# Retention in groups of 64 rows, the way into the feed-forward part reordered, and part of the first pair's preparation moved beside its retention

### What does this kernel compute?

```python
x = x + tanh(g_xattn[0]) * retention(layernorm(x), ctx, ctx)
x = x + tanh(g_ffn[0]) * ffn(layernorm(x))

def retention(Q, K, V):                 # q, k: rotated per head, scaled by position
    scores = einsum('bhsd,bhtd->bhst', q, k) * D   # D: gamma_h ** (s - t) for s >= t, else 0
    return einsum('bhst,bhtd->bhsd', scores, v)

def ffn(h):
    for blk in range(3):
        y = qlora_linear(h, 2 * blk)               # x @ dequant(q, scale).T + bias + (x @ la.T) @ lb.T
        y = gelu(layernorm(y) * gamma[blk] + beta[blk])
        h = qlora_linear(y, 2 * blk + 1) + h
    return h
```

### What does the change do?

- Scores are made per unit by eight matmuls, each on 64 of the 128 contraction rows: the keys are kept with the other head of a pair zeroed, and the queries spread over two positions instead of eight. Two matmuls on the two row groups write two banks. ACT makes three copies per transposed unit instead of two.
- The state is kept as 64 by 64 blocks, and each chunk has its own buffer. The unit's output is formed feature by token, copied by ACT, and transposed by two PE transposes.
- The first half of the next part's features (slot 0's transposes) go to banks 0 and 1 and are issued in the last unit; the last unit's transposes come after the first tile of the first linear layer.
- For the first pair, retention waits for slot 0 alone. Slot 1's queries, keys and values, the bias rows and the weights are made by steps between the units of retention, the scaling of the weights by POOL. The 2 MB of rotation tables are no longer loaded: DVE expands them from two small tables.

```diff
             def spread_queries(p, s):
...
+                for half in range(2):
+                    cols = slice(half * S // 2, (half + 1) * S // 2)
+                    sp.wait_ge(t_ev, 3 * (UNITS * p + T * s + T // 2 * (half + 1)))
+                    for r in range(P // PAIR_W):
+                        rows = slice(r * PAIR_W, (r + 1) * PAIR_W)
+                        sp.dma_start(q_two[rows, s, :, r % 2, cols], qT[rows, s, :, cols]).then_inc(two_in[half][s], 16)
...
+            for k in range(NF):
+                pool.wait_ge(scale_in[k], 16)
+            for l in range(LAYERS):
+                pool.wait_ge(w_deq, l + 1)
+                for k in range(NF):
+                    pool.tensor_tensor(weight(l)[:, k], weight(l)[:, k], w_scale[:, k, l * D:(l + 1) * D],
+                                       ALU.mult).then_inc(w_scaled, 1)
...
                 act.activation(qT[:, s, :, cols], halves[:, 0:NF], ACT.Copy).then_inc(t_ev, 1)
-                act.activation(kT[:, s, :, cols], halves[:, NF:2 * NF], ACT.Copy).then_inc(t_ev, 1)
+                keys = halves[:, NF:2 * NF].rearrange("p f (c n) -> p f c n", c=NC)
+                for a in range(2):
+                    act.activation(k_head[:, s, :, NC * t:NC * (t + 1), a, :], keys, ACT.Identity,
+                                   scale=const[:, C_HEAD + a:C_HEAD + a + 1]).then_inc(t_ev, 1)
...
+            def prepare_beside_first(u):
+                if 1 <= u <= T:
+                    evacuate_qk(0, T + u - 1, bank[7])
+                if u == 0:
+                    spread_values(0, 1)
+                if u == 2:
+                    act.wait_ge(q_in, 16)
+                    for l in range(LAYERS):
+                        dequantise(l)
+                if u == 3:
+                    act.wait_ge(bias_centred, BLOCKS)
+                    act.wait_ge(bias_set, 1)
+                    bias_part(0)
+                if u in (T + 1, T + 2):
+                    j = u - T
+                    act.wait_ge(bias_rest, j)
+                    bias_part(j)
+                if u >= T + 2:
+                    centre_w1(u - T - 2)
...
+            def evacuate_scores(p, u, r):
+                pairs = NF * NC * 2
+                dve.wait_ge(score_ps, UNITS * p + u + 1)
+                if u >= 2:
+                    dve.wait_ge(out_ps, UNITS * p + u - 1)
+                dve.tensor_tensor(sT[:, u % 2, r].rearrange("p (g n) -> p g n", n=C),
+                                  score_bank(u, r)[:, :].rearrange("p (g n) -> p g n", n=C),
+                                  causal.unsqueeze(1).broadcast_to([P, pairs, C]), ALU.mult).then_inc(score_ev, 1)
             def evacuate_state(p, s, k):
...
+                dve.wait_ge(state_ps, (CHUNKS - 1) * (SLOTS * p + s) + k + 1)
+                dve.tensor_tensor(state[:, s, k + 1], state_bank[:, 0:NF * GROUP_W].rearrange("p (f n) -> p f n", f=NF),
+                                  diag16.unsqueeze(1).broadcast_to([P, NF, GROUP_W]), ALU.mult).then_inc(state_ev, 1)
...
+                for r in range(GROUPS):
+                    evacuate_scores(p, 0, r)
+                for u in range(UNITS):
+                    s, t = u // T, u % T
+                    if u == 0:
+                        evacuate_state(p, 0, 0)
+                    if p == 0 and T + 1 <= u:
+                        add_lora(2 * (u - T - 1))
+                    if u + 1 < UNITS:
+                        evacuate_scores(p, u + 1, 0)
+                    if t < T - 1:
+                        evacuate_state(p, s, NC * t + 1)
+                    if u + 1 < UNITS:
+                        evacuate_scores(p, u + 1, 1)
+                    if u >= 1:
                         residual_x1(p, u - 1)
+                    if u + 1 < UNITS:
+                        evacuate_state(p, (u + 1) // T, NC * ((u + 1) % T))
+                    if u >= 1:
                         x1_statistics(p, u - 1)
+                    if p == 0 and T + 1 <= u:
+                        add_lora(2 * (u - T - 1) + 1)
+                    if p == 0:
+                        prepare_beside_first(u)
                 if more:
                     x_statistics(p + 1, 0, 0)
                 residual_x1(p, UNITS - 1)
...
+            def add_lora(l):
+                dve.wait_ge(w_scaled, NF * (l + 1))
                 dve.wait_ge(lora_ps, l + 1)
                 if l % 2 == 1:
-                    dve.tensor_tensor(weight(l).rearrange("p k o -> p (k o)"), bank[l][:, :],
+                    dve.tensor_tensor(weight(l).rearrange("p k o -> p (k o)"), bank[7][:, :],
                                       weight(l).rearrange("p k o -> p (k o)"), ALU.add).then_inc(w_ready, 2)
-                for k in range(NF) if l % 2 == 0 else []:
-                    dve.scalar_tensor_tensor(weight(l)[:, k], bank[l][:, k * D:(k + 1) * D], 1.0, weight(l)[:, k],
+                    return
+                for k in range(NF):
+                    dve.scalar_tensor_tensor(weight(l)[:, k], bank[7][:, k * D:(k + 1) * D], 1.0, weight(l)[:, k],
                                              ALU.mult, ALU.add, accum_out=w1_sum[:, l // 2, k:k + 1]).then_inc(w_ready, 1)
-            dve.wait_ge(w_ready, 2 * LAYERS)
+                dve.wait_ge(w_ready, 2 * l + 2)
+                dve.scalar_tensor_tensor(w1_minus_mean[:, l // 2], w1_sum[:, l // 2], 2.0 / D, minus_half[:, 0:NF],
+                                         ALU.mult, ALU.mult).then_inc(w1_mean, 1)
+            def prepare_beside_first(u):
+                if u < 2:
+                    prepare_first_q(1, u, 1)
+                if u == 2:
+                    centre_bias()
+            def expand_tables(t):
+                quarters = [P, 2, HEADS, HD]
+                for side, done in ((0, q_tab), (1, k_tab)):
+                    dve.tensor_tensor(tab[:, t, 2 * side:2 * side + 2].rearrange("p a (h e) -> p a h e", e=HD),
+                                      rotary[:, t, 2 * side:2 * side + 2].unsqueeze(2).broadcast_to(quarters),
+                                      decay[:, t, side].unsqueeze(1).unsqueeze(3).broadcast_to(quarters),
+                                      ALU.mult).then_inc(done, 1)
...
+            for t in range(T):
+                expand_tables(t)
+            for t in range(0, T, 2):
+                x_statistics(0, 0, t)
+                prepare_first_q(0, t)
+            for t in range(0, T, 2):
+                x_statistics(0, 1, t)
...
+            def scores(p, u):
                 s, t = u // T, u % T
...
+                if t % 2 == 0:
+                    pe.wait_ge(two_in[t // 2][s], 16 * (P // PAIR_W) * (p + 1))
+                    pe.wait_ge(t_ev, 3 * (UNITS * p + u + 2))
+                if t == 0:
+                    pe.wait_ge(v_ready, 4 * (SLOTS * p + s + 1))
                     pe.wait_ge(ctx_in[s], 16 * (p + 1))
...
+                if u == 0 and p >= 1:
+                    pe.wait_ge(t_ev, 3 * UNITS * (p + 1))
+                if u >= 2:
+                    pe.wait_ge(score_ev, GROUPS * (UNITS * p + u - 1))
+                for f in range(NF):
+                    for c in range(NC):
+                        chunk = NC * t + c
+                        for r in range(GROUPS):
+                            rows = slice(GROUP_W * r, GROUP_W * (r + 1))
+                            col = (NC * f + c) * 2 * C
+                            last = pe.matmul(score_bank(u, r)[:, col:col + 2 * C],
+                                             k_head[rows, s, f, chunk].rearrange("p a n -> p (a n)"),
+                                             q_two[rows, s, f, :, chunk * C:(chunk + 1) * C], start=True, stop=True,
+                                             skip_group_check=True)
                 last.then_inc(score_ps, 1)
             def update_state(p, s, k):
                 t, c = k // NC, k % NC
-                n = (NC * T - 1) * (SLOTS * p + s) + k
-                if k >= 1:
+                n = (CHUNKS - 1) * (SLOTS * p + s) + k
+                keys = slice(c * C, (c + 1) * C)
+                if n >= 1:
                     pe.wait_ge(state_ev, n)
...
+                if s == 0 and k == 0:
+                    pe.wait_ge(t_ev, 3 * (UNITS * (p + 1) if p >= 1 else T))
+                    if p >= 1:
+                        pe.wait_ge(o_ev, 2 * SLOTS * p)
                 for f in range(NF):
...
+                    for g in range(GROUPS):
+                        col = f * P + GROUP_W * g
+                        last = pe.matmul(state_bank[GROUP_W * g:GROUP_W * (g + 1), f * GROUP_W:(f + 1) * GROUP_W],
+                                         kr[keys, s, t, col:col + GROUP_W], ctx[keys, s, t, col:col + GROUP_W],
+                                         start=(k == 0 and f == 0), stop=(k == CHUNKS - 2), skip_group_check=True)
                 last.then_inc(state_ps, 1)
+            def out_from_scores(p, u):
                 s, t = u // T, u % T
...
```

(141 more changed lines are left out.)

273 lines of the change are left out of this document (89 added, 184 removed).

### Where does the old version spend its time?

One profiled execution on the slowest core, in us unless ns is written; L12 is line 12 of the kernel. 1 busy time (PEld: TensorE's weight loads), 2 busy tenths in 40 slices (PEclk: granted clock), 3 DMA queues, 4 the chain that ended last, 5 costly groups with the idle time before them and its releaser, 6 DMA issues.

```text
span 400.0 us, 10117 instructions
## 1 busy us (share of the span) xinstructions
PE 352.8 (88%) x4152; PEld 250.3 (63%) x4152; DVE 287.3 (72%) x690; ACT 204.4 (51%) x397; POOL 217.1 (54%) x286
## 2 busy tenths in 40 slices
PE   0344499989999999989999999889999999999984
PEld 0222155668888555768887555678887455788772
DVE  2799777689864877788856777789666777556655
ACT  4446612366777503356767313367777203566561
POOL 7699901777778311878778114678777012223320
PEclk9999999999999999999999999999999999999999
DMA  8964212030030243030030423110020600000003
GB/s 258 374 154 85 32 24 87 27 106 2 0 54 0 32 131 109 2 106 0 2 54 0 89 75 108 38 69 2 6 47 2 157 5 4 2 0 2 1 2 105
DMA packets 17372, 23.51 MB, mean 59 GB/s; under 512 B 1837, under 2 KB 14253, under 8 KB 16942
## 3 DMA queue, kind: packets, MB, share of 16 engines
q1 hardware_dynamic: 16592, 22.03, 20.2%
q10 hardware_dynamic: 734, 0.83, 0.8%
HBM read 14.46 MB, written 4.19 MB: 47 GB/s over the span
## 4 chain that ended last, share of the span: by engine, by line
PE 68%; DVE 16%; ACT 6%; DMA 3%; issue 3%; POOL 2%; SPq 0%; DVEq 0%; POOLq 0%; ACTq 0%
PE bank L728 15%; PE bank L828 8%; PE bank L867 7%; PE bank L836 7%; PE bank L762 6%; PE bank L854 5%; PE bank L781 4%; PE bank L873 4%; PE bank L785 3%; DMA tab<-in_tables 3%; DVE u_lo L604 3%; ACT u_hi L376 3%; PE bank L827 3%; PE bank L792 2%; PE bank L746 2%
## 5 line engine op out<-in xcount | busy, mean ns | idle before, releaser
L270 POOL TENSOR_TENSOR ve<-mv,eps 128x2 f32<-128x2 f32 x64 | 15.9, 249 | 141.4 <-DVE mv L549 141.1
L728 PE MATMUL bank<-q_wide,kT 128*64 128x512 f32 x256 | 70.1, 622 | 7.7 <-DVE w L686 7.7
L543 DVE BATCH_NORM_STATS2 st<-bank 128x6 f32<-128x256 f32 x96 | 36.4, 420 | 28.0 <-PE bank L836 28.0
L828 PE MATMUL bank<-w,h 128*128 128x256 f32 x192 | 56.3, 380 | 0.0
L571 DVE TENSOR_TENSOR shared<-bank,const 128x512 f32<-128x512 f32 x64 | 44.1, 690 | 16.1 <-PE bank L728 15.8
L272 POOL TENSOR_TENSOR rs<-ve,minus_half 128x2 f32<-128x2 f32 x64 | 52.7, 823 | 5.0
L350 ACT ACTIVATE zn<-bank,rs 128x256 f32<-128x256 f32 x96 | 40.1, 470 | 29.5 <-POOL rs L272 29.5
L358 ACT ACTIVATE u_exact<-bank 128x256 f32<-128x256 f32 x32 | 12.3, 384 | 83.3 <-PE bank L762 83.3
L836 PE MATMUL bank<-w,h 128*128 128x256 f32 x192 | 53.9, 379 | 0.0
L238 POOL TENSOR_TENSOR k_prod<-ctx,tab 128x512 f32<-128x512 f32 x32 | 41.6, 1301 | 14.9 <-DMA ctx<-in_ctx 14.8
L762 PEld LDWEIGHTS bank<-shared,v_chunk 128*32 128x32 f32 x1024 | 17.4, 110 | 51.5 <-DVE shared L571 27.3
(11 more groups left out here) (81 smaller groups left out, 696.4 us busy)
## 6 DMA issues: line engine op xcount, KB each, us to landing
x<-in_x SPq DMA_DIRECT2D x8, 512.0 KB, 3.6
ctx<-in_ctx SPq DMA_DIRECT2D x8, 512.0 KB, 4.7
q_wide<-qT SPq DMA_DIRECT2D x64, 64.0 KB, 2.4
out<-zn SPq DMA_DIRECT2D x8, 512.0 KB, 4.5
tab<-in_tables SPq DMA_DIRECT2D x2, 1024.0 KB, 11.1
shared<-in_scales SPq DMA_DIRECT2D x2, 768.0 KB
x<-in_qweights SPq DMA_DIRECT2D x1, 1024.0 KB, 14.7
zn<-in_qweights SPq DMA_DIRECT2D x1, 512.0 KB, 14.0
```

The lines of the kernel that those rows point to most:

```text
L728: last = pe.matmul(bank[i % 2][c * C:(c + 1) * C, :], kT[:, s, f, cols], q_wide[:, s, f, :, cols], start=True, stop=True)
L828: pe.matmul(out, hT[s][:, 0, t * P:(t + 1) * P], w1[:, blk, 0, :], start=False, stop=False, skip_group_check=True)
```

### How fast was the old version?

| what | before |
|---|---|
| median of 3 runs (range) | 401.65 us (401.46 to 401.7) |
| the profiled execution's time | 402.06 us |
| its span in the profile | 400.0 us |
| PE busy (matmuls) | 352.8 us, 88% of the span |
| DVE busy | 287.3 us, 72% |
| ACT (ScalarE) busy | 204.4 us, 51% |
| POOL busy | 217.1 us, 54% |
| chain of waits that ended last | PE 68%, DVE 16%, ACT 6%, DMA 3%, issue 3%, POOL 2% |

### Faster or slower?

The edit cost 6.9% of the run time.

The changed kernel takes 429.73 us (median of 4 runs, 427.9 to 430.33) against 401.56 us: a ratio of 1.069 with a 95% interval of 1.066 to 1.073. It is 28 us slower. The forecast was 375 us. Ratios here leave out executions that took over 1.5% longer than the fastest of their kernel.

The account below looks back on a forecast made before the run. The prediction took PE to bound retention before the change, and DVE to bound the first pair's retention after it. From 401.65 us it took 13 for the later pairs and 13 for the first: about 375 us, 8 in 10 between 361 and 387.

Parts of the forecast that it names:

- The start: First pair: retention starts near 33 us instead of 45.69, with tables expanded on DVE and slot 0 alone ahead.
- The first pair's net gain: First pair: about 13 us gained all told, although some 11 us of DVE work move into its retention.
- The rival named in the prediction: 64-row matmuls not side by side, first retention stalled on POOL and ACT: about 408 us; slower by over 0.2% given 0.06.
- The unit of retention: One retention unit: from 3.76 to 3.2 us, about 0.55 saved, with PE at some 2.7 and DVE about 2.7.
- The later pairs: Three pairs after the first: 13 us saved from shorter units; reordered entry's 1 us a pair offset by ACT's key copies.
- the 4.5 forecast: Retention of each later pair: 4.5 us saved over eight units, at about 0.55 us a unit.

### Why was the prediction wrong?

The main cause of the measured outcome is the work that the change put beside the first retention and into the feed-forward part behind it. With all of it done ahead of that retention again, and the 64-row retention and the reordered entry kept, the kernel took 407.95 us (402.63 to 409.70) instead of 429.73; the kernel before takes 401.56.

- **The start** was right. The first scores were forecast near 33 us and came at 30.2 us, against 45.7 before, since the tables no longer come by DMA and slot 0 alone is waited for.
- **The first pair's net gain** is the step that failed. The forecast moved 11 us of DVE work into a retention that DVE would bound, had PE's former waits filled by it, and counted 13 us won, which is what the earlier start alone gives: the work beside retention was put at nothing. The second retention began 33 us later than before (168.3 against 135.2 us). DVE did not bound it: from 65 to 75 us it was busy for 2.3 of 10. What set the pace was the order of the steps in the engines' queues, at three places.
  - PE waited 5.3 and 4.7 us for slot 1's queries, because their transposes, ACT's copies and the spreading DMA began only one to two units ahead of their use.
  - PE's clock fell to 0.50 in the first of those waits, and after the second it stayed there until near 100 us, so that a unit's scores took 2.0 us instead of 1.09. Keeping PE busy in just these two waits, with needless work, made the kernel 7.2 us faster. With slot 1's operands ahead, the clock fell at a 2 us wait for DVE instead, and only 2.7 us were won.
  - In the feed-forward part POOL waited for ACT's rounding of weights behind the GELU, and put 1.3 us of subtraction and 4 us of preparation ahead of the next layer norm. With the subtraction behind the preparation the kernel took 421.05 us, 8.7 us less, and that part 59.1 us instead of 67.5.
- **The rival named in the prediction** (64-row matmuls that don't run side by side, and a first retention stalled by POOL's scaling and ACT's copies, 408 us) had the right sign and partly the right place, the first pair and ACT's copies. Its first half did not come: the scores of a unit fell from 1.87 to 1.09 us. It was short by 22 us; the fall of the clock and the longer feed-forward part are not in it.
- **The unit of retention** was right in what it gave, partly by luck. The forecast was 0.55 us saved, from 3.76 to 3.2; over four units in a row it was 0.56, from 3.86 to 3.30 (the 3.76 us were a unit with one update of the state less than most). But PE was to fall to 2.7 us, with the rest lost in the exchange of buffers with DVE, and PE stayed wall to wall. The scores fell from 1.87 us (1.01 and 0.86 for the two groups) to 1.09, not to half, the way into token order only from 0.47 to 0.37, and the state and output matmuls, for which the forecast had no term, rose from 1.55 to 1.95.
- **The later pairs** were to gain 13 us, chiefly from a shorter unit, and gained 4.6, of which 3.7 lie in the last pair, which prepares no next one. This is the second step that failed. Retention was shortened by only 2.6 us in the second pair (first scores to last normalisation: 36.3 us before, 33.7 after), as POOL waits for the next pair's context and rotates its keys between the two slots' inverse deviations. Without these rotations and that wait, the second and third pair took 84.2 us each instead of 86.9 and 87.9, and the second retention 32.0 us: 4.3 less than before, near the 4.5 forecast. So the gain was there, and POOL's work hid it. The feed-forward part grew from 51.2 to 53.1 us there; that ACT's third copy of the transposed operands is behind it was argued from the chain, where these copies stand, and not tried.

What remains open is why the clock did not come back between 66 and 100 us, with PE nearly without a wait. The low-rank products, on 32 of the 128 rows, ran in this stretch. With 96 rows instead, the one traced execution had the clock back near 69 us and took 425.83 us, but the median of four was 432.12 us, so that these products are the cause isn't shown.

The page "TensorE: Matmul & The Clock Gate" of the Trainium skill says in its Part 1 that "the default state is throttled, and activity releases the throttle". The trace agrees for the fall, at 0.57 in the first stretch in which PE was busy for 0.69 of 5 us. It differs for the release: from 70 to 80 us PE was busy for all ten, at 0.50.

### What carries over to other kernels?

Work that an idle engine could do is not free if another in-order queue then meets it in the wrong place: ask of each moved step which later step of the same queue now stands behind it, and how far ahead of its use it begins. A wait of PE can cost twice, by itself and by the lower clock of what follows, as the two waits did here. The kernel that began its scores at 56.9 us and kept PE wall to wall took 407.95 us, the one that began at 30.2 and stopped took 429.73. When several stages are changed at once, read each stage's first and last instruction in both traces before judging any of them: here the retention itself had become faster, by 0.56 us a unit. And compare units that do the same steps: the one read for the forecast had one step less than most.

### What did the runs show of the hardware?

- The granted clock is shown as 1.00 from the start of the span, yet in the kernel after the first 16 records of the scores took 2.03 us at 30.15 us, and 1.16 us at 32.49 us: the first is the time that they took at 0.50 later (2.08 us at 49.31 us). In that early stretch the durations, not the clock's row, tell the level. The page "TensorE: Matmul & The Clock Gate" of the Trainium skill warns, in "Seeing it yourself", against fully trusting single records of the clock; the trace agrees here.
- Two groups of 64 rows side by side took 1.09 us for 16 records of 128 columns, 68 ns a record, where transposes of 128 rows took 109 ns a record (8 in 0.87 us): a gain of 1.6. The page "TensorEngine Tiling (Array Packing)" of the Trainium skill, in "Theoretical Speedup", has up to 2 for a dimension of at most 64; the 1.6 measured here lies below that. For 64 by 64 blocks of 64 columns, eight records took 0.38 us, 47 ns each.
- A wait of 1.3 us (in the kernel with needless matmuls) or 2 us (in the one with slot 1's operands ahead) was followed by the fall of the clock, while the kernel before ran at 1.00 all through its first feed-forward part, past a wait of 1.3 us at its entry, and the kernel with all preparation ahead did past one of 3.7 us. The length of a wait alone doesn't tell whether the clock falls.
